# Routing the needed rows of two node tiles over the DMA engines in a sparse graph-convolution kernel

## The chip, the cores and the metric

The kernel runs on the 8 cores of one Trainium2 chip. Each core has its own engines: TensorE (PE, matrix products into PSUM), VectorE (DVE), ScalarE (ACT), GpSimd (POOL, which here also issues the indirect gathers), SyncE (SP, which issues the plain transfers), and 16 DMA engines. The time is the device time of one launch, that of the slowest core, in microseconds. The cores do not talk to each other; each works on its own 512 nodes.

## The reference

There are 4096 nodes with 256 features `x`, and a 0/1 adjacency matrix `adj` (4096 x 4096, float32) that is dense at low node numbers and thin at high ones. What is computed:

```python
h = maximum(layernorm(x), 0)
A = adj + eye(4096)
deg = A.sum(axis=1)
dinv = where(deg > 0, rsqrt(deg), 0)
A = A * dinv[:, None] * dinv[None, :]
hw = concatenate([h[:2048] @ weightr, h[2048:] @ weightd])
out = x + leaky_relu(A @ hw + bias, 0.01)
```

A core needs, of the 3584 nodes that are not its own, only those that one of its own nodes is joined to. For these it needs the features and the degree, and the degree is the sum of a row of 4096 numbers that no one has summed before: the whole row has to be read.

## The kernel before

**Tiles.** The nodes that are not the core's own are dealt into 28 tiles of 128, one node to a partition (lane). The core's columns of the adjacency matrix for all 32 tiles are loaded as plain transfers (`adjT`, 1 MB for four tiles). VectorE takes the maximum of each node's 512 columns (`find_needed`, line 356); where it is zero the node is not needed and its entry in the list `fetch` is set out of bounds, so that the gather skips that lane.

**Gathers.** POOL issues one indirect gather for each tile, in order. For tiles 0 to 23 a gathered row is the node's 256 features and its 4096 adjacency entries (17,408 bytes) into one of six ring slots. Tiles 24 to 27 are the direct tiles: their features are loaded early as a plain transfer, so only the 4096 entries are gathered (16,384 bytes), and tile 27 comes in three parts of columns. Gather t waits until its list is ready and until tile t - 6 has been consumed by VectorE and ScalarE. Which of the 16 DMA engines carries a lane's row is taken to follow from the lane: `engine_of(partition) = 8 * (partition // 64) + (partition // 4) % 8`, eight lanes to an engine. The host deals the nodes over the lanes by it, but which nodes are needed depends on the core's columns.

**What happens to a tile.** For each of tiles 0 to 23 ScalarE sums 2176 of the row's columns (line 267), VectorE sums the rest (line 368), takes mean and variance of the features and writes the rectified features to one of eight buffers `g`. In groups of two or four tiles VectorE adds the sums, inverts degree times variance (lines 389 to 392), ScalarE takes the root (line 280), VectorE makes the scale (lines 407 to 410) and ScalarE scales the features (line 288). TensorE then adds the tile to `z_ps` (line 600): half 0 collects tiles 0 to 13, half 1 tiles 14 to 23. VectorE takes each half out (`take_z`, line 522) and TensorE multiplies it with the weights (lines 626 and 633).

**Direct tiles.** These go the other way around: their rectified features are turned by TensorE (line 647), copied by ScalarE (line 296), multiplied with the weights (line 657) and copied back (line 300), all during tiles 4 to 12 of TensorE's loop and tiles 10 to 18 of ScalarE's. What is left for the end is the degree, the scale of the 128x256 block (line 458) and four products with the scaled columns (line 666).

**Order.** Each engine runs a list written out by hand and stalls on semaphores in it. Constants such as `SPREAD_AFTER`, `OWN_ADDS_AFTER` and `TURN_AFTER` say behind which tile of the engine's own loop a piece of other work stands; the engines are at different tiles at the same time, ScalarE and VectorE some six tiles ahead of TensorE. Behind tile 24's sums VectorE and ScalarE do the degree, root and scale of tile 24, then the same for 25, for 26, and at last for 27, whose degree is made at line 470. Three blocks of PSUM are shared: `y_ps` and `list_ps` hold temporary results until the outputs and products need them, `deg_ps` holds the column sums and then the turned features. `dinv_diag` is not used after line 616 has read it.

Of the kernel before, what the change touches and what calls it, by code (L numbers as in the profile page):

```python
# [11 lines left out]
ALU = mybir.AluOpType  # L12
# [26 lines left out]
GROUPS = ((0, 4), (4, 8)) + tuple((t, t + 2) for t in range(8, DIRECT[0], 2))  # L39
SCALED_AT = {6: (0, 1), 7: (2, 3), 10: (4, 5), 11: (6, 7), 12: (8, 9), 14: (10, 11)}  # L40
# [25 lines left out]
def build_program():  # L66
# [15 lines left out]
    with ExitStack() as ctx:  # L82
# [22 lines left out]
        warm = sb("warm", [P, 1])  # L105

# [37 lines left out]
        consts_in = sem("consts_in")  # L144
        got = [sem(f"got{s}") for s in range(RING)]
# [51 lines left out]
        turned_block = deg_ps[:, 0:C]  # L197
        weighed_block = list_ps[:, 0:C]
# [19 lines left out]
        def _(pool):  # L218
# [14 lines left out]

            pool.wait_ge(columns_in[OPEN_AT], 16)
            for t in range(OTHERS):
                pool.wait_ge(fetch_ready, t + 1)
# [21 lines left out]
        def _(act):  # L258
# [23 lines left out]
            def take_group_roots(i):  # L282
                take_roots(i + 1, *GROUPS[i])
# [7 lines left out]
            def direct_roots(n):  # L291
                take_roots(len(GROUPS) + n + 1, DIRECT[n], DIRECT[n] + 1)
# [37 lines left out]
            direct_roots(0)  # L330
            sum_tile(DIRECT[1])
            direct_roots(1)
# [12 lines left out]
        def _(dve):  # L345
# [19 lines left out]
            def sum_columns(t, a, b, total):  # L365
                half = (b - a) // 2
                left, right = columns(t, a, a + half), columns(t, a + half, b)
                return mark(nc.vector.scalar_tensor_tensor(out=left, in0=left, scalar=0.0, in1=right, op0=ALU.add,  # L368
                                                           op1=ALU.add, accum_out=total))
# [63 lines left out]

            def add_direct_sums(t):
# [14 lines left out]
            def scale_direct(n):  # L449
                t = DIRECT[n]  # L450
                one = slice(t, t + 1)
                dve.wait_ge(rooted, len(GROUPS) + n + 1)
# [85 lines left out]

            for t in range(DIRECT[0]):
# [48 lines left out]
        def _(pe):  # L588
# [172 lines left out]
```

## Time and profile before

| | |
|---|---|
| median of 3 runs | 159.75 us (159.26 to 159.97) |
| the profiled execution | 160.03 us |
| its slowest core (core 2), first to last instruction | 158.2 us |
| spans of cores 0 to 7 | 156.9, 153.6, 158.2, 155.1, 152.8, 155.0, 155.7, 153.6 us |
| busy on core 2: PE / DVE / ACT / POOL | 107.9 / 109.0 / 86.5 / 45.7 us |
| moved by DMA on core 2 | 45.74 MB, 289 GB/s over the span |

A core's span runs from its first to its last instruction, and a launch lasts as long as the slowest. A row of a time line gives start, duration, engine and line, the operation with out<-in and the number of instructions merged in it, and in square brackets how long its engine sat idle before it and what ended that. A float32 product of TensorE shows as two passes, so that the two products which add a tile to `z_ps` are four rows. The chain of waits is followed back from the last instruction to what released each step.

### The profile page before, as it was taken

The page shows a single profiled execution, that of the slowest core. Times are in us where ns is not written, and L with a number is a line of the kernel's source. Part 1 is how long each engine was busy: PE and PEld are TensorE (multiplying, and loading weights), DVE is VectorE, ACT ScalarE, POOL GpSimd, SP SyncE. Part 2 cuts the span into 40 slices and gives each one's busy share as a digit, 9 for nine tenths or more (in the row PEclk, how much of TensorE's full clock was granted, in tenths as well). Part 3 has the DMA queues.
Part 4 walks back from the last instruction along what each step waited for, and adds up shares of the span by engine and source line. Part 5 has one row for each costly group of instructions (what it writes and reads, how often), then busy time and mean ns, then how long its engine had stood idle before and what let it go on. Part 6 is the DMA issues. An engine that isn't in the chain of part 4 may idle for free.

```text
span 158.2 us, 1229 instructions; the slowest of 8 cores (152.8 to 158.2 us)
## 1 busy us (share of the span) xinstructions
PE 107.9 (68%) x290; PEld 47.2 (30%) x290; DVE 109.0 (69%) x329; ACT 86.5 (55%) x118; POOL 45.7 (29%) x44
## 2 busy tenths in 40 slices
PE   0002999999914000499297999989999994889460
PEld 0000121111104000243133555544564441358340
DVE  0499797991896383999900849725898847698763
ACT  8993000000776372984807789691496675634740
POOL 8992000671016222216310315220232570000000
PEclk9999999999996555579959999999999999999999
DMA  4999999999999999998999999999999999961003
GB/s 123 237 275 329 327 340 356 327 348 308 345 343 335 335 330 326 321 308 279 361 295 308 301 332 348 326 317 357 317 330 342 335 325 307 306 252 66 12 0 133
DMA packets 6137, 45.74 MB, mean 289 GB/s; under 512 B 2236, under 2 KB 2237, under 8 KB 3063
## 3 DMA queue, kind: packets, MB, share of 16 engines
q0 software_dynamic: 4256, 35.18, 66.6%
q1 hardware_dynamic: 1874, 10.49, 20.9%
q14 instruction: 5, 0.04, 0.1%
q8 instruction: 2, 0.03, 0.1%
HBM read 71.83 MB, written 0.52 MB: 457 GB/s over the span
## 4 chain that ended last, share of the span: by engine, by line
DMA 47%; ACT 21%; PE 15%; DVE 7%; issue 4%; SPq 2%; POOL 1%; POOLq 0%; DVEq 0%
DMA slots<-table,fetch 20%; ACT slots L267 15%; DMA adjT<-columns 14%; DMA slots<-last,fetch 13%; PE z_ps L600 10%; ACT g L288 4%; PE z_ps L622 3%; SPq L208 2%; PE list_ps L657 1%; DVE own_rows L582 1%; DVE own_rows L585 1%; ACT relu_turned L296 1%; DVE z_sb L522 1%; POOL slots L248 1%; ACT root L280 1%
## 5 line engine op out<-in xcount | busy, mean ns | idle before, releaser
L267 ACT ACTIVATE slots<-slots 128x2176 f32<-128x2176 f32 (+4 forms) x30 | 55.4, 1846 | 41.4 <-DMA slots<-table,fetch 37.8
L600 PE MATMUL z_ps<-adjT,g 128*128 128x512 f32 x96 | 46.2, 626 | 22.0 <-ACT g L288 22.0
L244 POOL DMA_INDIRECT slots<-table,fetch x24 | 25.8, 1077 | 74.8 <-ACT slots L267 43.2
L591 PE MATMUL deg_ps<-adjT,ones 128*1 128x512 f32 x64 | 29.0, 615 | 15.0 <-DMA adjT<-columns 15.0
L368 DVE SCALAR_TENSOR_TENSOR slots<-slots 128x960 f32<-128x960 f32 (+4 forms) x30 | 33.1, 1106 | 1.8 <-DMA slots<-direct_rows,fetch 1.8
L600 PEld LDWEIGHTS z_ps<-adjT,g 128*128 128x128 f32 x96 | 18.4, 198 | 44.0 <-ACT g L288 24.6
L382 DVE BATCH_NORM_STATS2 stats<-slots 128x6 f32<-128x256 f32 x24 | 10.1, 422 | 12.5 <-DMA slots<-table,fetch 12.5
L359 DVE TENSOR_REDUCE most<-adjT 128x4 f32<-128x2048 f32 x7 | 16.0, 2281 | 1.7 <-DMA adjT<-columns 1.6
L591 PEld LDWEIGHTS deg_ps<-adjT,ones 128*1 128x1 f32 x64 | 5.4, 86 | 37.6 <-issue 37.6
L288 ACT ACTIVATE g<-g,c 128x256 f32<-128x256 f32 x24 | 10.8, 498 | 3.7 <-DVE c L410 3.7
L262 ACT ACTIVATE slots<-ones 128x4352 f32<-128x4352 f32 x3 | 11.2, 3812 | 0.0
L232 POOL MEMSET slots<- 128x4352 f32 x3 | 11.0, 3714 | 0.0
L407 DVE TENSOR_TENSOR square<-root 128x2 f32<-128x2 f32 (+1 forms) x10 | 1.6, 160 | 11.9 <-ACT root L280 11.9
L374 DVE TENSOR_SCALAR g<-slots,meanvar 128x256 f32<-128x256 f32 x24 | 8.5, 353 | 0.9
L280 ACT ACTIVATE root<-inverse 128x2 f32<-128x2 f32 (+2 forms) x14 | 2.8, 197 | 10.7 <-DVE inverse L392 7.4
L622 PE MATMUL z_ps<-adjT,own_rows 128*128 128x512 f32 x16 | 8.4, 654 | 0.0
L666 PE MATMUL y_ps<-direct,adjT 128*128 128x256 f32 x16 | 4.3, 393 | 3.2 <-DVE direct L458 3.2
L248 POOL DMA_INDIRECT slots<-direct_rows,fetch x3 | 4.1, 1355 | 7.8 <-ACT slots L267 7.1
L488 DVE TENSOR_SCALAR own_rows<-xs,meanvar 128x256 f32<-128x256 f32 x4 | 6.0, 1548 | 0.0
L522 DVE TENSOR_TENSOR z_sb<-z_ps,dinv_row 128x512 f32<-128x512 f32 x4 | 2.6, 685 | 4.6 <-PE z_ps L600 4.6
L267 ACT ACTIVATION_READ_ACCUMULATOR slots<-slots 128x1 f32 x30 | 5.6, 188 | 0.0
L481 DVE BATCH_NORM_STATS2 stats<-xs 128x6 f32<-128x256 f32 x4 | 1.4, 414 | 6.0 <-DMA xs<-x_own 6.0
(82 smaller groups left out, 107.7 us busy)
## 6 DMA issues: line engine op xcount, KB each, us to landing
adjT<-columns SPq DMA_DIRECT2D x7, 1024.0 KB, 20.2
adjT<-own_columns SPq DMA_DIRECT2D x1, 1024.0 KB, 10.2
xs<-x_own SPq DMA_DIRECT2D x1, 512.0 KB, 5.2
direct<-x_direct SPq DMA_DIRECT2D x1, 512.0 KB, 6.9
w_sb<-weights SPq DMA_DIRECT2D x1, 512.0 KB
out<-own_rows SPq DMA_DIRECT2D x2, 256.0 KB, 2.1
slots<-table,fetch POOLq DMA_INDIRECT x24, 18.1
slots<-direct_rows,fetch POOLq DMA_INDIRECT x3, 20.0
```

The source lines that it names most:

```text
L232: nc.gpsimd.memset(slots[:, s, :], 0.0).then_inc(slot_cleared[s], 1)
L244: nc.gpsimd.indirect_dma_start(out=slots[:, t % RING, :], out_offset=None, in_=table[:, :], in_offset=at, bounds_check=DIRECT[0] * P - 1, ...
L262: nc.scalar.activation(slots[:, s, :], ones[:, 0:1].broadcast_to([P, ROW]), ACT.Copy, scale=0.0).then_inc(slot_cleared[s], 1)
L267: nc.scalar.activation(cols, cols, ACT.Copy, accum_out=total).then_inc(act_summed, 1)
L288: nc.scalar.activation(g[:, t % BUFS, :], g[:, t % BUFS, :], ACT.Copy, scale=c[:, t:t + 1]).then_inc(g_ready, 1)
L359: step(nc.vector.tensor_reduce(most[:, s], adjT[:, s, :], AX_X, ALU.max, apply_absolute_value=True))
L368: return mark(nc.vector.scalar_tensor_tensor(out=left, in0=left, scalar=0.0, in1=right, op0=ALU.add, op1=ALU.add, accum_out=total))
L374: return nc.vector.tensor_scalar(g[:, t % BUFS, :], x_rows(t), meanvar[:, t, 0:1], 0.0, ALU.subtract, ALU.max)
L382: read = mark(nc.vector.bn_stats(stats[:, t, :], x_rows(t)))
L591: ins = pe.matmul(colsum_ps, ones[:, 0:1], adjT[:, t, :], start=(first and t == t0), stop=(last and t == t1 - 1))
L600: ins = pe.matmul(z_ps[:, half, k, :], g[:, t % BUFS, k * P:(k + 1) * P], adjT[:, t, :], start=first, stop=last)
L622: pe.matmul(z_ps[:, o // OWN_HALF, k, :], g_own[:, o, k * P:(k + 1) * P], adjT[:, OTHERS + o, :], start=False, stop=False)
```

## The change

The needed rows of tiles 24 and 25 no longer go to their own lanes. On the chip, the kernel counts how many rows each DMA engine carries for all other tiles, ranks the needed nodes of the tile, ranks the 128 lanes by how full their engine would be (water filling: the r-th needed node goes to the r-th lowest place), and fetches each node into the lane of its rank. The lane map is a one-hot matrix. After the sums, TensorE multiplies them with that matrix, so that each sum returns to its node's lane. Tile 25 is routed after tile 24's rows are counted in.

The ranking is done by matrix products: TensorE's `compare_levels` and `rank_nodes` stand behind tiles 5 and 7 of its loop, VectorE's `rank_needed` and `make_route` behind tiles 12, 13 and 15 of its own. At the end tiles 24 and 25 are closed together as one group: sums, one-hot products, degrees, one root, scales. On TensorE the products of tile 24 with the columns move from before to behind the weighting of the second half.

```diff
+ROUTED = DIRECT[:2]
+CLOSED = GROUPS + ((ROUTED[0], ROUTED[-1] + 1),)
+ENGINES = 16
+LANES = P // ENGINES
+OFFSET = 2 * P
+NEEDS_AFTER = 12
+FIRST_ROUTE_AFTER = 13
+SECOND_ROUTE_AFTER = 15
+RANKS_AFTER = 5
+SECOND_LEVELS_AFTER = 7
...
+            nc.gpsimd.iota(engine_row, pattern=[[8, 2], [0, 2], [1, 8], [0, 4]], base=-NONE, channel_multiplier=0,
...
+                if t in ROUTED:
+                    pool.wait_ge(route_ready, ROUTED.index(t) + 1)
+                else:
+                    pool.wait_ge(fetch_ready, t + 1)
...
             sum_tile(DIRECT[0])
-            direct_roots(0)
             sum_tile(DIRECT[1])
-            direct_roots(1)
+            take_group_roots(len(GROUPS))
...
+            def make_route_tables():
+                dve.wait_ge(route_consts, 1)
+                nc.vector.tensor_tensor(dinv_diag[:, 2, :], engine_row, ident[:], ALU.mult)
+                step(nc.vector.tensor_tensor(dinv_diag[:, 3, :], order_row, ident[:], ALU.mult))
+                nc.vector.tensor_reduce(engine_col[:], dinv_diag[:, 2, :], AX_X, ALU.add)
+                step(nc.vector.tensor_reduce(order_col[:], dinv_diag[:, 3, :], AX_X, ALU.add))
+                nc.vector.tensor_scalar(same_engine[:], engine_row, engine_col[:], -1.0, ALU.is_equal, ALU.mult)
+                mark(nc.vector.tensor_scalar(tie_order[:], id_row[:, 0:ENGINES], engine_col[:], order_col[:],
+                                             ALU.is_ge, ALU.add))
+
+            def count_rows(n):
+                rows = rows_here[:, n:n + 1]
+                nc.vector.tensor_scalar(rows_wide[:], ones[:, 0:ENGINES], rows, None, ALU.mult)
+                nc.vector.tensor_scalar(rows_by_engine[:], id_row[:, 0:ENGINES], engine_col[:], rows, ALU.is_equal,
+                                        ALU.mult).then_inc(rows_counted, 1)
+
+            def rank_needed():
+                dve.wait_ge(dinv_row_made, 1)
+                step(nc.vector.tensor_scalar(most[:], picked[:], 0.0, None, ALU.is_lt))
+                rows = rows_here[:, 0:1]
+                step(nc.vector.tensor_reduce(rows, most[:, 0:ROUTED[0]], AX_X, ALU.add))
+                step(nc.vector.scalar_tensor_tensor(out=rows, in0=most[:, LAST - 1:LAST], scalar=rows,
+                                                    in1=most[:, LAST:], op0=ALU.add, op1=ALU.add))
+                count_rows(0)
+                for n, t in enumerate(ROUTED):
+                    nc.vector.tensor_scalar(dinv_diag[:, 2 + n, :], ranking[:], most[:, t:t + 1], None,
+                                            ALU.mult).then_inc(ranking_ready, 1)
+
+            def make_route(n):
+                t = ROUTED[n]
+                dve.wait_ge(ranks_made, 1)
+                dve.wait_ge(levels_made, n + 1)
+                step(nc.vector.tensor_scalar(lower[:], levels(n), float(LANES), float(2 * LANES), ALU.max, ALU.min))
+                step(nc.vector.tensor_reduce(place[:, n:n + 1], lower[:], AX_X, ALU.add))
+                step(nc.vector.tensor_scalar(lane_map(n), ranks[:, n * P:(n + 1) * P], place[:, n:n + 1], None,
+                                             ALU.is_equal))
+                step(nc.vector.tensor_tensor(dinv_diag[:, 2 + n, :], lane_map(n), id_row[:], ALU.mult))
+                step(nc.vector.tensor_reduce(source[:, n:n + 1], dinv_diag[:, 2 + n, :], AX_X, ALU.add))
+                nc.vector.tensor_scalar(fetch[:, t:t + 1], source[:, n:n + 1], float(NONE + n * P), None,
+                                        ALU.add).then_inc(route_ready, 1)
+                if n == 0:
+                    step(nc.vector.scalar_tensor_tensor(out=rows_here[:, 1:2], in0=source[:, 0:1], scalar=0.0,
+                                                        in1=rows_here[:, 0:1], op0=ALU.is_lt, op1=ALU.add))
+                    count_rows(1)
+
+            def take_returned():
+                s = slice(ROUTED[0], ROUTED[-1] + 1)
+                dve.wait_ge(returned, 1)
+                step(nc.vector.tensor_scalar(degree[:, s], routed_degrees, 1.0, None, ALU.add))
+                invert_degrees(s)
+
+            def scale_routed():
+                step(make_scales(len(CLOSED), *CLOSED[-1]))
+                dve.wait_ge(weighed_copied, len(ROUTED))
+                for n, t in enumerate(ROUTED):
+                    nc.vector.tensor_scalar(direct[:, n, :], direct[:, n, :], c[:, t:t + 1], None,
+                                            ALU.mult).then_inc(direct_ready, 1)
...
+            make_route_tables()
...
+                if t == NEEDS_AFTER:
+                    rank_needed()
+                if t == FIRST_ROUTE_AFTER:
+                    make_route(0)
+                if t == SECOND_ROUTE_AFTER:
+                    make_route(1)
...
             for n in range(2):
-                sum_direct(DIRECT[n])
-                if n == 1:
-                    take_z(1)
-                add_direct_sums(DIRECT[n])
-                invert_direct(DIRECT[n])
-                scale_direct(n)
+                sum_routed(DIRECT[n])
+            take_z(1)
+            take_returned()
+            scale_routed()
...
+            def rank_nodes():
+                pe.wait_ge(ranking_ready, len(ROUTED))
+                pe.matmul(ranks, ones[:], dinv_diag[:, 2:2 + len(ROUTED), :].rearrange("p n q -> p (n q)"),
+                          start=True, stop=True).then_inc(ranks_made, 1)
+
+            def compare_levels(n):
+                pe.wait_ge(rows_counted, n + 1)
+                pe.matmul(levels(n), same_engine[:], rows_wide[:], start=True, stop=False)
+                pe.matmul(levels(n), ones[:], rows_by_engine[:], start=False, stop=False)
+                pe.matmul(levels(n), ident[:], tie_order[:], start=False, stop=True).then_inc(levels_made, 1)
+
+            def return_sums():
+                pe.wait_ge(act_summed, ROUTED[-1] + 1)
+                pe.wait_ge(routed_summed, len(ROUTED))
+                pe.wait_ge(relu_turned_ready, len(DIRECT))
+                for n, t in enumerate(ROUTED):
+                    pe.matmul(routed_degrees[:, n:n + 1], lane_map(n), sum_dve[:, t:t + 1], start=True, stop=False)
+                    ins = pe.matmul(routed_degrees[:, n:n + 1], lane_map(n), sum_act[:, t:t + 1], start=False,
+                                    stop=True)
+                ins.then_inc(returned, 1)
...
+                if t == RANKS_AFTER:
+                    compare_levels(0)
+                    rank_nodes()
+                if t == SECOND_LEVELS_AFTER:
+                    compare_levels(1)
...
-            add_direct(0)
+            return_sums()
             weigh_second()
-            for n in range(1, len(DIRECT)):
+            for n in range(len(DIRECT)):
```

## Rows read from the trace of the kernel before

**Rows 1.** Spans and mean granted TensorE clock of the cores.
```profile
core 0: 156.9 us, clock 0.911
...
core 2: 158.2 us, clock 0.923
```

**Rows 2.** Chain of waits of core 2, its end (start us, us, what).
```profile
125.92 20.51 DMA slots<-last,fetch
...
149.70 0.17 DVE degree L470
```

**Rows 3.** DMA traffic of core 2 in 40 equal slices of the span.
```profile
GB/s 123 237 275 329 327 340 356 327 348 308 345 343 335 335 330 326 321 308 279 361 295 308 301 332 348 326 317 357 317 330 342 335 325 307 306 252 66 12 0 133
```

**Rows 4.** Chain of waits of core 0.
```profile
92.80 0.86 PE list_ps L657 x4
...
148.35 0.17 DVE degree L470
```

**Rows 5.** Chain of waits of core 7.
```profile
89.51 0.88 PE list_ps L657 x4
...
145.06 0.17 DVE degree L470
```

**Rows 6.** Time line of core 2's TensorE, 78 to 92 us.
```profile
78.21 2.83 PE L600 MATMUL z_ps<-adjT,g 128*128 128x512 f32 x4 [3.08 <-ACT g L288]
...
83.44 0.61 PE L647 MATMUL deg_ps<-ident,direct 128*128 128x128 f32 x4
83.89 1.88 PE L600 MATMUL z_ps<-adjT,g 128*128 128x512 f32 x4
86.92 1.98 PE L600 MATMUL z_ps<-adjT,g 128*128 128x512 f32 x4 [1.15 <-ACT g L288]
...
90.45 1.03 PE L657 MATMUL list_ps<-w_sb,relu_turned 128*128 128x256 f32 x4
91.32 0.61 PE L647 MATMUL deg_ps<-ident,direct 128*128 128x128 f32 x4
```

**Rows 7.** Core 2 by line and form: busy us, mean ns | idle before.
```profile
L455 DVE TENSOR_SCALAR square<-square,kept 128x1 f32<-128x1 f32 x4 | 1.1, 273 | 0.1
...
L507 DVE TENSOR_SCALAR dinv_diag<-ident,dinv_own 128x128 f32<-128x128 f32 x4 | 0.9, 292 | 0.0
```

**Rows 8.** Time line of core 2's VectorE, two of its waits.
```profile
40.15 0.43 DVE L382 BATCH_NORM_STATS2 stats<-slots 128x6 f32<-128x256 f32 x1 [3.55 <-DMA slots<-table,fetch]
...
108.56 1.29 DVE L522 TENSOR_TENSOR z_sb<-z_ps,dinv_row 128x512 f32<-128x512 f32 x2 [4.61 <-PE z_ps L600]
```

**Rows 9.** Time line of core 2, 90 to 98 us.
```profile
90.39 0.16 DVE L392 SCALAR_TENSOR_TENSOR inverse<-degree,inverse 128x2 f32<-128x2 f32 x1
...
91.52 0.37 ACT L300 COPY direct<-list_ps 128x256 f32<-128x256 f32 x1 [1.37 <-PE list_ps L657]
...
94.47 0.16 DVE L407 TENSOR_TENSOR square<-root 128x2 f32<-128x2 f32 x1 [2.03 <-ACT root L280]
...
95.20 1.03 PE L657 MATMUL list_ps<-w_sb,relu_turned 128*128 128x256 f32 x4
...
97.13 0.35 ACT L300 COPY direct<-list_ps 128x256 f32<-128x256 f32 x1
```

**Rows 10.** One stretch of core 2: length, PE busy, granted clock, DMA share, GB/s.
```profile
80.00:81.00 1.00, 1.00 (x3) 0.50 0.96 296
```

**Rows 11.** Time line of core 0's TensorE behind its wait.
```profile
79.70 3.78 PE L600 MATMUL z_ps<-adjT,g 128*128 128x512 f32 x4 [6.30 <-ACT g L288]
...
85.63 0.61 PE L647 MATMUL deg_ps<-ident,direct 128*128 128x128 f32 x4
```

**Rows 12.** Time line of core 3's TensorE behind its wait.
```profile
76.42 1.98 PE L600 MATMUL z_ps<-adjT,g 128*128 128x512 f32 x4 [3.08 <-ACT g L288]
```

**Rows 13.** Time line of core 0 at the end of the table tiles.
```profile
135.96 3.70 PE L600 MATMUL z_ps<-adjT,g 128*128 128x512 f32 x8 [1.43 <-ACT g L288]
...
143.94 1.48 DVE L368 SCALAR_TENSOR_TENSOR slots<-slots 128x1280 f32<-128x1280 f32 x1
```

More of the change, by code:

```diff
@@ L105, in build_program @@
         warm = sb("warm", [P, 1])
+        same_engine = sb("same_engine", [P, P])
+        ranking = sb("ranking", [P, P])
+        id_row = sb("id_row", [P, P])
+        tie_order = sb("tie_order", [P, ENGINES])
+        engine_col = sb("engine_col", [P, 1])
+        order_col = sb("order_col", [P, 1])
+        rows_here = sb("rows_here", [P, 2])
+        rows_wide = sb("rows_wide", [P, ENGINES])
+        rows_by_engine = sb("rows_by_engine", [P, ENGINES])
+        lower = sb("lower", [P, ENGINES])
+        place = sb("place", [P, len(ROUTED)])
+        source = sb("source", [P, len(ROUTED)])
         most = sb("most", [P, OTHERS])
@@ L144, in build_program @@
         consts_in = sem("consts_in")
+        route_consts = sem("route_consts")
+        ranking_ready = sem("ranking_ready")
+        ranks_made = sem("ranks_made")
+        rows_counted = sem("rows_counted")
+        levels_made = sem("levels_made")
+        route_ready = sem("route_ready")
+        routed_summed = sem("routed_summed")
+        returned = sem("returned")
         got = [sem(f"got{s}") for s in range(RING)]
@@ L197, in build_program, with levels, lane_map @@
         turned_block = deg_ps[:, 0:C]
+        engine_row, order_row = dinv_diag[:, 0, :], dinv_diag[:, 1, :]
+        ranks = y_ps[:, 1, 0:len(ROUTED) * P]
+        routed_degrees = deg_ps[:, 0:len(ROUTED)]
+        def levels(n):
+            return y_ps[:, 0, n * ENGINES:(n + 1) * ENGINES]
+        def lane_map(n):
+            return dinv_diag[:, n, :]
         weighed_block = list_ps[:, 0:C]
@@ L232, in _ @@
                 nc.gpsimd.memset(slots[:, s, :], 0.0).then_inc(slot_cleared[s], 1)
+            nc.gpsimd.iota(engine_row, pattern=[[8, 2], [0, 2], [1, 8], [0, 4]], base=-NONE, channel_multiplier=0,
+                           allow_small_or_imprecise_dtypes=True)
+            nc.gpsimd.iota(order_row, pattern=[[0, 2], [-4, 2], [0, 8], [-1, 4]], base=ENGINES - 1,
+                           channel_multiplier=0, allow_small_or_imprecise_dtypes=True)
+            nc.gpsimd.iota(id_row[:], pattern=[[1, P]], base=-NONE, channel_multiplier=0,
+                           allow_small_or_imprecise_dtypes=True)
+            nc.gpsimd.memset(ranking[:], -1.0).then_inc(pool_step, 1)
+            pool.wait_ge(pool_step, 2)
+            nc.gpsimd.affine_select(out=ranking[:], in_=ranking[:], compare_op=ALU.is_gt, fill=0.0, base=0,
+                                    pattern=[[1, P]], channel_multiplier=-1).then_inc(pool_step, 1)
+            pool.wait_ge(pool_step, 3)
+            nc.gpsimd.affine_select(out=ranking[:], in_=ranking[:], compare_op=ALU.not_equal, fill=float(OFFSET),
+                                    base=0, pattern=[[1, P]], channel_multiplier=-1).then_inc(route_consts, 1)
             pool.wait_ge(columns_in[OPEN_AT], 16)
             for t in range(OTHERS):
-                pool.wait_ge(fetch_ready, t + 1)
+                if t in ROUTED:
+                    pool.wait_ge(route_ready, ROUTED.index(t) + 1)
+                else:
+                    pool.wait_ge(fetch_ready, t + 1)
                 if t < RING:
@@ L282, in take_group_roots @@
             def take_group_roots(i):
-                take_roots(i + 1, *GROUPS[i])
+                take_roots(i + 1, *CLOSED[i])
             def scale_tiles(i, tiles):
@@ L291, in direct_roots @@
             def direct_roots(n):
-                take_roots(len(GROUPS) + n + 1, DIRECT[n], DIRECT[n] + 1)
+                take_roots(len(CLOSED) + n - 1, DIRECT[n], DIRECT[n] + 1)
             def copy_turned(n):
@@ L363, in find_needed, with add_halves, sum_columns @@
                                         ALU.add).then_inc(fetch_ready, CHUNK)
-            def sum_columns(t, a, b, total):
+            def add_halves(t, a, b, total):
                 half = (b - a) // 2
                 left, right = columns(t, a, a + half), columns(t, a + half, b)
-                return mark(nc.vector.scalar_tensor_tensor(out=left, in0=left, scalar=0.0, in1=right, op0=ALU.add,
-                                                           op1=ALU.add, accum_out=total))
+                return nc.vector.scalar_tensor_tensor(out=left, in0=left, scalar=0.0, in1=right, op0=ALU.add,
+                                                      op1=ALU.add, accum_out=total)
+            def sum_columns(t, a, b, total):
+                return mark(add_halves(t, a, b, total))
             def rectify(t):
@@ L432, in sum_direct, with sum_routed @@
                 sum_columns(t, DIRECT_ACT_COLS, N, sum_dve[:, t:t + 1])
+            def sum_routed(t):
+                dve.wait_ge(got[t % RING], arrived(t))
+                add_halves(t, DIRECT_ACT_COLS, N, sum_dve[:, t:t + 1]).then_inc(routed_summed, 1)
             def add_direct_sums(t):
```

2 lines of the change are left out of this document (1 added, 1 removed).

## The prediction, made before the changed kernel ran

> **What bounds the kernel now.** I read the spans of all cores first. The number that counts is the slowest core's: core 2, 158.2 us, with core 0 next at 156.9 [rows 1]; the program's own time is 160.03 us, 1.83 us outside the span.
>
> Then the chain of waits of core 2, from its end. It ends on the last node tile: the gather issued at 125.92 us lands 20.51 us later, and the sum of that tile's degrees (L470) comes at 149.70 [rows 2]. The traffic says why it lands late. It falls from about 330 GB/s to 252, 66 and 12 GB/s in three slices of 3.96 us [rows 3]: 0.33 x 3.96 = 1.3 MB that would take 3.96 us at 330 GB/s trickle for over 8 us. Some DMA engines have run out of rows and others have not. Counting needed rows in the reference's inputs, by the kernel's own rule for a lane's engine, core 2 asks one engine for 142 rows and has a mean of 127.7; this is the imbalance that the change addresses.
>
> But the second slowest core is not late for that reason. In the chains of cores 0 and 7 [rows 4, 5] the product of the first direct tile with the weights (L657) ends at 93.66 and 90.39 us, and L470 follows 54.69 and 54.67 us later. Two cores with different data and different DMA, the same interval to 0.02 us: from there on these cores follow one schedule of ScalarE, VectorE and TensorE and no transfer. On core 2 the same interval is 149.70 - 91.48 = 58.22 us [rows 2, 6], so its transfers cost it 3.5 us, and below that lies the schedule. Whatever lengthens the schedule lengthens every core at once; core 0 reaches it last. So I follow the schedule at the places where the change puts new instructions.
>
> **The change, part by part.**
>
> *Constants and tables.* POOL's new iotas and selects stand before its long wait for columns; VectorE's six table instructions (about 1.4 us by [rows 7]) fall into its 3.55 us wait ahead of the first tile [rows 8]. Zero; without that cover 1.4 us, once.
>
> *First stall of TensorE.* VectorE counts needed rows behind tile 12, but TensorE is told to use the counts directly behind its own tile 5, and its queue runs in order. On core 2 TensorE ends tile 5 at 83.89 + 1.88 = 85.77 [rows 6]. VectorE leaves the degree work of tile 12 about 0.08 us after 90.39 [rows 9]. The new work there: comparison and reduction, ordered, 0.2 us each; an ordered instruction with a scalar operand, 0.31 (0.27 and the hand-over) [rows 7]; two unordered ones, together about 0.4. The counts are there at 91.6. So TensorE waits 5.8 us where it waited 1.15 us. It then runs three small products, two passes each as its rows show, at 0.16 us a pass (four passes from 91.32 took 0.61) [rows 6], 0.95 us, and the ranking product, two passes at 0.22 (L657: four in 0.87), 0.43 us. The ranking operands, 128x128 at 0.29 [rows 7], are ready at 92.0 and hide behind the small products. Tile 6 starts at 93.0 instead of 86.92: +6.1 us. Nothing covers this: ScalarE sat idle 1.37 us for exactly the product (L657) that comes behind tile 6 [rows 9], so its sums of tile 13 and on are late by the whole. Bounds: counts at 91.3 and free products +4.5; counts at 92 and products at half clock +7.8.
>
> *The clock behind it.* After a wait of 3.08 us TensorE's granted clock on core 2 was 0.50 (1.2 of 2.4 GHz) [rows 10], and the eight passes from 78.21 to 83.44 took 5.23 us, against 3.53 from 86.92 to 90.45 [rows 6]: 1.7 lost. On core 0 a wait of 6.30 us was followed by 5.93 us, 2.4 lost [rows 11]. On core 3, 3.08 us of waiting cost nothing (1.98 us for four passes) [rows 12]. My wait of 5.8 us lies nearest to core 0's: I take +2.2, bounds 0 and 2.4. The Trainium skill (TensorE: Matmul & The Clock Gate, What's actually happening) says that the clock is at half rate by default and that only activity releases it. By that rule each stall would pay in full, 2.4 and 1.7, and the sum below would be 1.05 us more; core 3's row shows a wait that paid nothing.
>
> *Second stall.* Behind tile 7 TensorE wants counts that include the first routed tile; VectorE makes them behind tile 13. Let T be the end of TensorE's turn of the second direct tile, 91.93 before [rows 6]. VectorE is held by a root from ScalarE and starts at 94.47 = T + 2.54 [rows 9]; three steps at 0.2, so the route begins at T + 3.1. It is six ordered steps (0.2 to 0.33 each, 1.65 together with the store of the list) and the two counting ones, 0.4: counts at T + 5.15, small products done at T + 6.1. Tile 8 started at T + 1.55 before, so +4.55 us. ScalarE's copies behind it came at 97.13, when L657's four passes of 95.20 had ended at 96.07 and the turn's four at 96.52; the second copy, 0.26 us on, had some 0.85 us to spare [rows 9]: +3.7. Bounds 2.6 (steps at 0.2, passes half the price) and 5.0. TensorE waits 3.4 us here; waits as long lost 1.7 on core 2 and nothing on core 3, so +0.85 for the clock, bounds 0 and 1.7.
>
> *Second route.* 1.5 us on VectorE behind tile 15, in front of its wait of 4.61 us for TensorE [rows 8]: zero; it would cost 1.5 if TensorE were early, and TensorE is late.
>
> *The end.* On core 0 TensorE ends the table tiles at 135.96 + 3.70 = 139.66 [rows 13]. Then eight passes of the one-hot products, 1.3 us; VectorE's degree and three inversion steps, 0.8; ScalarE's root, 0.2; three scaling steps, 0.6; two multiplications of 128x256, 0.75. The sum of tile 26 can start at 143.35 where it started at 143.94 [rows 13], because the two tiles share one round trip: -0.6. Behind the one-hot products TensorE's queue holds the second half's weighting and three direct tiles, 40 passes at 0.22: to 149.7, about when the last tile is scaled. The bounds are -1.6 (passes of 0.05) and +1.0 (every hand-over late).
>
> Sum: 6.1 + 2.2 + 3.7 + 0.85 - 0.6 = +12.25 us on the schedule. Core 0: 156.9 + 12.25 = 169.15, and 1.83 outside the span makes 171.0 us against the profiled 160.03. The median of the runs, 159.75, lies 0.28 below the profiled one; I predict 170.7 us. All low bounds give +5.5 (164.0), all high ones +17.9 (176.3).
>
> **The rivals.** *The balance wins.* TensorE does not lose time at the two new waits, the engines end together, and core 2's last rows land near 138.4 + 4 = 142.4 us; core 0 sets the time by its schedule: 156.9 - 0.6 + 1.83 - 0.28 = 157.9 us, faster by 1.2%. For it: by the count the fullest engine of core 2 falls from 142 to 132 rows. Against it: the counts would have to be ready by about 87 us, and VectorE reaches tile 12's end at 90.4. It decides as long as the stalls cost the schedule less than 158.2 - 156.9 + 0.6 = 1.9 us. Chance 0.08.
>
> *The balance does nothing and the stalls cost nothing.* Rows are equal but the engines are not equally fast; core 2 stays at 158.2, and the time near 159.8. No row shows a packet's engine. The Trainium skill (DMA: Bandwidth & Descriptors, Latency and other measured facts) says that engines 7 and 15 are usually slower than the rest, which would leave such a tail; no row here can show it. Chance 0.03.
>
> *One stall only.* VectorE's second counts are early enough, and only 6.1 + 2.2 - 0.6 remain: 156.9 + 7.7 + 1.55 = 166.2, or 164 without the clock. Against it: the route behind tile 13 hangs on a root that ScalarE can only take after TensorE's own turn. Chance 0.07.
>
> *The gathers come late as well.* Each gather waits until a slot six tiles older is consumed, so late sums make late issues. If the last ones still took 20.51 us [rows 2] from an issue 12.85 us later, core 2's last rows would land at 159.3 and L470 come 3.3 us behind, at 162.6, against 148.35 + 12.25 = 160.6 on core 0: 172.7 us. Against it: most of the 20 us is queueing behind earlier gathers, which would be late too; an emptier queue is a shorter one. Chance 0.05.
>
> **How the numbers follow.** The two stalls, with transfers hidden: 0.77, by itself 166.5 to 174. The range for 8 in 10 reaches from 164, which takes in one stall and the low bounds, to 175; outside lie the two rivals without stalls, 0.11, and some 0.05 above. A run can tell about 0.5% from no change: faster 0.08, within 0.5% 0.03, slower 0.89.
>
> **What would show it.** TensorE's rows on any core: a wait of 5 to 6 us on VectorE ahead of the first small product behind tile 5, a second of 3 to 4 us behind tile 7, granted clock 0.50 in the stretch after at least the first. ScalarE's wait for L657's successor rises from 1.4 to 8 or 9 us. L657's end to L470 grows less than the whole, as the first stall lies before it: measured from the copy of the first turned tile to L470, the interval of every core grows by about 12 us and becomes the same on all of them. The traffic should thin out between the 95th and 115th microsecond and end more abruptly than 252, 66, 12. I am wrong if the counts stand ready when TensorE reaches tile 6, or if ScalarE does not wait there.

## The result, and the profile after

The changed kernel takes 171.67 us (median of 10 runs, 171.11 to 172.68) where the kernel before took 159.55 us (157.88 to 160.51) on the same chip: a ratio of 1.0771, 95% interval 1.0734 to 1.0808. It is slower by 12.1 us; 170.7 us had been forecast, and 171.67 lies in the range of 164 to 175. The profiled execution took 171.16 us. (Ratios leave disturbed executions out; for one kernel below, early, that leaves four of twelve, the median of its twelve is 158.42 us, and the execution in its trace, 157.58 us, is not one of the four.) Its spans (us, and the mean granted clock of TensorE):

```profile
core 0: 169.4 us, clock 0.899
core 1: 164.1 us, clock 0.906
...
core 4: 169.4 us, clock 0.888
```

Before, core 2 was alone at the end with 158.2 us [rows 1]. Now cores 0 and 4 share it, and core 1, the quickest, is slower than the slowest was. Everything has moved, not only the core with the late transfers. The page of core 4, granted clock in tenths and traffic in 40 slices of 4.2 us:

```profile
PEclk9999999999985556995975597599999999999999
...
GB/s 135 248 280 335 335 323 340 340 336 299 341 329 325 329 329 314 320 345 325 329 290 376 259 95 70 296 288 49 275 325 152 306 256 315 311 317 276 66 0 124
```

Two things differ from the line of before [rows 3]. In the middle, between the 97th and the 119th microsecond, the traffic falls to 95, 70 and 49 GB/s: few gathers are under way. And the granted clock falls to 0.5 again ahead of the holes, in the 22nd and 23rd slices and in the 26th. TensorE's time line of core 0 (start, length, idle time ahead and what ended it; L752 to L754 are the three small products of a comparison, L747 the ranking, L726 a tile's passes, L769 an own tile's, L804 the direct tile with the weights, L657 before):

```profile
85.40 1.88 PE L726 MATMUL z_ps<-adjT,g 128*128 128x512 f32 x4
93.26 0.61 PE L752 MATMUL y_ps<-rows_wide,same_engine 128*128 128x16 f32 x2 [5.97 <-DVE rows_by_engine L548]
...
94.56 1.20 PE L747 MATMUL y_ps<-dinv_diag,ones 128*128 128x256 f32 x2
95.56 3.03 PE L726 MATMUL z_ps<-adjT,g 128*128 128x512 f32 x4
98.42 1.88 PE L769 MATMUL z_ps<-adjT,own_rows 128*128 128x512 f32 x4
100.14 1.03 PE L804 MATMUL list_ps<-w_sb,relu_turned 128*128 128x256 f32 x4
...
101.45 1.88 PE L726 MATMUL z_ps<-adjT,g 128*128 128x512 f32 x4
106.81 0.40 PE L752 MATMUL y_ps<-rows_wide,same_engine 128*128 128x16 f32 x2 [3.48 <-DVE rows_by_engine L548]
...
107.50 3.19 PE L726 MATMUL z_ps<-adjT,g 128*128 128x512 f32 x4
110.49 1.54 PE L804 MATMUL list_ps<-w_sb,relu_turned 128*128 128x256 f32 x4
```

Tile 5 has run by 87.28, and TensorE stands 5.97 us until VectorE has counted; behind tile 7 it stands 3.48 us more. On cores 2 and 4 the two waits are the same to the last digit. Behind them TensorE works slowly: tile 6 takes 3.03 us and tile 8 3.19 us, against 1.88 for tile 5 and 7. Stretches of core 0 (length, busy time of PE, PEld, DVE, ACT and POOL with counts, granted clock, DMA share, GB/s):

```profile
88.00:93.00 5.00, 0.00 (x0) 0.00 (x0) 3.77 (x18) 3.67 (x7) 1.80 (x2) 0.80 0.87 270
93.30:95.50 2.20, 2.20 (x8) 2.08 (x9) 2.14 (x7) 0.00 (x0) 0.00 (x0) 0.50 0.94 328
95.60:97.00 1.40, 1.40 (x3) 0.63 (x2) 0.00 (x0) 0.00 (x0) 0.00 (x0) 0.50 0.85 323
107.60:109.60 2.00, 2.00 (x4) 0.77 (x4) 1.86 (x10) 0.00 (x0) 0.12 (x1) 0.62 0.90 287
```

The clock went down while TensorE stood, so the small products and most of tile 6 ran at 1.2 GHz. What waits behind this is ScalarE, whose copies of the turned (L353) and of the weighted direct tile (L357) mark the schedule:

```profile
85.60 0.37 ACT L353 COPY relu_turned<-deg_ps 128x256 f32<-128x256 f32 x1 [6.55 <-PE deg_ps L794]
101.20 0.37 ACT L357 COPY direct<-list_ps 128x256 f32<-128x256 f32 x1 [9.54 <-PE list_ps L804]
...
112.06 0.37 ACT L357 COPY direct<-list_ps 128x256 f32<-128x256 f32 x1 [5.15 <-PE list_ps L804]
```

ScalarE's wait for the first product was 1.37 us before [rows 9] and is 9.54 us now. While it stands it makes no sums, so slots come free late and gathers are issued late: on core 4 none between 89.32 and 103.18 us, and a single one, at 107.75, between 103.18 and 115.20. These are the two holes in the traffic. The end of the schedule, the last tile's degrees (L470 before), on core 0:

```profile
160.83 0.16 DVE L533 TENSOR_REDUCE degree<-last_sums 128x1 f32<-128x7 f32 x1
```

From the first copy of a turned tile (L353, 85.60) I measure to the four copies of weighted tiles (L357) and to this sum. These five intervals separate the terms: the first holds the first stall, the second both, and what lies between the fourth and the last is the end. Read in the same way from core 0 of the kernel before, the changed one and the eight variants introduced below (some have other line numbers), in us:

| kernel | 1st | 2nd | 3rd | 4th | last sum |
|---|---|---|---|---|---|
| before | 7.43 | 13.04 | 20.82 | 32.04 | 62.08 |
| changed | 15.60 | 26.46 | 34.43 | 45.64 | 75.23 |
| first_later | 7.43 | 18.26 | 26.26 | 37.47 | 66.95 |
| second_later | 15.55 | 21.17 | 30.53 | 41.74 | 70.46 |
| both_later | 7.43 | 13.27 | 22.41 | 33.62 | 62.36 |
| own_lanes | 15.71 | 26.57 | 34.54 | 45.75 | 74.49 |
| filled | 13.36 | 22.52 | 30.49 | 41.71 | 70.44 |
| first_by_one | 13.33 | 18.94 | 28.31 | 39.52 | 68.26 |
| early | 7.43 | 13.04 | 20.82 | 32.04 | 60.78 |
| early_own_lanes | 7.42 | 13.04 | 20.82 | 32.04 | 60.78 |

### The profile page after: what moved, and what is told of

It reads as the page before. It is cut to its first block, busy times and chain, and to the rows that moved or that the text cites. A ratio compares the mean times of both kernels' runs of the same rounds, so it can differ in the third digit from the quotient of the medians.

```text
span 169.4 us, 1301 instructions; the slowest of 8 cores (164.1 to 169.4 us)
## 1 busy us (share of the span) xinstructions
PE 117.0 (69%) x312; PEld 53.5 (32%) x312; DVE 114.5 (68%) x350; ACT 86.2 (51%) x117; POOL 48.8 (29%) x50
## 4 chain that ended last, share of the span: by engine, by line
DMA 44%; ACT 18%; PE 15%; DVE 10%; issue 6%; POOL 3%; SPq 2%; POOLq 0%; DVEq 0%
DMA slots<-table,fetch 20%; DMA adjT<-columns 13%; ACT slots L324 13%; DMA slots<-last,fetch 10%; PE z_ps L726 7%; ACT g L345 3%; PE z_ps L769 2%; POOL slots L301 2%; PE list_ps L804 2%; SPq L248 2%; DVE own_rows L708 1%; ACT relu_turned L353 1%; DVE own_rows L711 1%; PE deg_ps L794 1%; DVE z_sb L643 1%
## 5 line engine op out<-in xcount | busy, mean ns | idle before, releaser
L726 PE MATMUL z_ps<-adjT,g 128*128 128x512 f32 x96 | 50.6, 674 | 15.6 <-ACT g L345 15.6
L301 POOL DMA_INDIRECT slots<-table,fetch x24 | 26.3, 1094 | 86.6 <-ACT slots L324 48.2
L717 PE MATMUL deg_ps<-adjT,ones 128*1 128x512 f32 x64 | 29.5, 624 | 15.0 <-DMA adjT<-columns 15.0
L726 PEld LDWEIGHTS z_ps<-adjT,g 128*128 128x128 f32 x96 | 19.9, 215 | 38.1 <-issue 20.2
L357 ACT COPY direct<-list_ps 128x256 f32<-128x256 f32 x4 | 1.4, 360 | 17.0 <-PE list_ps L804 17.0
L769 PE MATMUL z_ps<-adjT,own_rows 128*128 128x512 f32 x16 | 8.1, 632 | 0.0
L752 PE MATMUL y_ps<-rows_wide,same_engine 128*128 128x16 f32 x4 | 1.2, 385 | 9.5 <-DVE rows_by_engine L548 9.5
L736 PE MATMUL deg_ps<-ones,deg_row 1*128 1x1 f32 x8 | 1.9, 350 | 6.7 <-ACT deg_row L373 6.7
```

The lines of the kernel that those rows point to most:

```text
L301: nc.gpsimd.indirect_dma_start(out=slots[:, t % RING, :], out_offset=None, in_=table[:, :], in_offset=at, bounds_check=DIRECT[0] * P - 1, ...
L717: ins = pe.matmul(colsum_ps, ones[:, 0:1], adjT[:, t, :], start=(first and t == t0), stop=(last and t == t1 - 1))
L726: ins = pe.matmul(z_ps[:, half, k, :], g[:, t % BUFS, k * P:(k + 1) * P], adjT[:, t, :], start=first, stop=last)
L769: pe.matmul(z_ps[:, o // OWN_HALF, k, :], g_own[:, o, k * P:(k + 1) * P], adjT[:, OTHERS + o, :], start=False, stop=False)
```

## The experiments

Theory A: TensorE's two waits in its ordered queue, with the lower clock behind them, cost their whole length on the schedule. Theory B: gathers issued late cost the time. Theory C: it is the new instructions themselves, wherever they stand. The first four kernels ran on one chip (before: 156.53 us, 17 runs), the other four on another (before: 156.53 us, 23 runs). Both have a lower time of before than the chip of the result, so ratios are compared and not times. What the first four texts expect in us refers to the chip of the result, and is read here against its 159.55 us.

**The first products two tiles later.**
```diff
-RANKS_AFTER = 5
+RANKS_AFTER = 7
```


> Only the ranking and the first level products move on TensorE, from behind tile 5 to behind tile 7, directly ahead of the second level products. Theory A (the two in-order waits of TensorE cost their whole length on the schedule): the first stall, some 8 us with its clock, is gone and the second stays, because its counts hang on VectorE's route behind tile 13; about 163 us, 161.5 to 165. Theory B (the gathers issued late are what costs, whatever TensorE does): time in proportion to how much of the traffic gap goes, no less than 167. Theory C (the new work on VectorE and the round trip of the sums cost it, not the waits): 170 or more.

Measured: 161.77 us, ratio 1.0347 (1.0299 to 1.0395), at the upper edge of what theory A gave (161.5 to 165 us, or 1.012 to 1.034).

**The second products two tiles later.**
```diff
-SECOND_LEVELS_AFTER = 7
+SECOND_LEVELS_AFTER = 9
```


> Only the second level products move, from behind tile 7 to behind tile 9. Theory A: the second stall, some 4.5 to 5 us with its clock, is gone and the first stays; about 166.7 us, 165.5 to 168. Theories B and C: 170 or more.

Measured: 164.59 us, ratio 1.0512 (1.0459 to 1.0564), inside what theory A gave (165.5 to 168 us, or 1.037 to 1.053).

**Both.**
```diff
-RANKS_AFTER = 5
-SECOND_LEVELS_AFTER = 7
+RANKS_AFTER = 7
+SECOND_LEVELS_AFTER = 9
```


> Both groups of products move two tiles on (behind tiles 7 and 9); nothing else changes. Theory A: no wait is left, the small products cost 0.5 to 1.5 us of the schedule, the tail gives some of it back and the balanced transfers take core 2 off the end: 158.0 to 160.5 us, about as fast as the kernel before. Theory B: 163 or more, as the gathers keep part of their gap. Theory C: 170 or more.

Measured: 156.09 us, ratio 0.9976 (0.9944 to 1.0008). With every instruction of the change still there, two constants take the whole loss away. The first stall alone costs 164.59 - 156.09 = 8.5 us, the second alone 161.77 - 156.09 = 5.7 us. The two are not terms of one sum: together they give 14.2 us, and the changed kernel lies only (1.0771 - 0.9976) x 156.53 = 12.4 above this one. With the first products moved the second wait is 2.39 us on core 0 and not 3.48, and the loss behind a wait differs from core to core. TensorE of core 6, both moved:

```profile
91.02 1.88 PE L726 MATMUL z_ps<-adjT,g 128*128 128x512 f32 x4
92.74 0.29 PE L752 MATMUL y_ps<-rows_wide,same_engine 128*128 128x16 f32 x2
...
93.33 0.68 PE L747 MATMUL y_ps<-dinv_diag,ones 128*128 128x256 f32 x2
93.84 1.88 PE L726 MATMUL z_ps<-adjT,g 128*128 128x512 f32 x4
```

No bracket, no wait: the counts are there first. The four products take 1.1 us at full clock. C falls as the main cause, but not to nothing: in the table the fourth copy comes 33.62 - 32.04 = 1.58 us later than before, and the end from there takes 28.74 us where it took 30.04. The new work costs 1.6 us and the joint closing of tiles 24 and 25 gives 1.3 back; it is the closing and not the lanes, as early_own_lanes, which closes jointly but does not route, has the same end on this core (60.78 - 32.04 = 28.74).

**Own lanes: the routing worked out, and not used.** The list goes to a buffer that nobody reads, tiles 24 and 25 are gathered in their own lanes, and the sums return through the identity. Their gathers still wait until the list has been worked out.
```diff
                 if t in ROUTED:
                     pool.wait_ge(route_ready, ROUTED.index(t) + 1)
-                else:
-                    pool.wait_ge(fetch_ready, t + 1)
+                pool.wait_ge(fetch_ready, t + 1)
...
-                nc.vector.tensor_scalar(fetch[:, t:t + 1], source[:, n:n + 1], ...
+                nc.vector.tensor_scalar(place[:, n:n + 1], source[:, n:n + 1], ...
...
-                    pe.matmul(routed_degrees[:, n:n + 1], lane_map(n), sum_dve[:, t:t + 1], ...
+                    pe.matmul(routed_degrees[:, n:n + 1], ident[:], sum_dve[:, t:t + 1], ...
```


> All of the routing is worked out and waited for, but tiles 24 and 25 are fetched into their own lanes and the sums come back through the identity. Theory A: transfers are hidden behind the late schedule, so the balance earns nothing here: 171 to 172.5 us. If the balance already pays in the changed kernel, taking it away costs up to 4 us: 173 to 176.

Measured: 169.2 us, ratio 1.0802 (1.0746 to 1.0857), beside the changed kernel's 1.0771 (1.0734 to 1.0808). The intervals overlap: inside the stalled schedule the balance earns nothing that can be told from zero. The run says nothing on theory B in the form that the routed gathers come late because they wait for their list, as they wait for it here too. The trace of the changed kernel does. On core 0 the second list is stored here, and the first routed gather issued:

```profile
118.55 0.15 DVE L573 TENSOR_SCALAR fetch<-source 128x1 uint32<-128x1 f32 x1
...
132.22 1.53 POOL L305 DMA_INDIRECT slots<-direct_rows,fetch  x1 [3.54 <-ACT slots L324]
```

The list is there 13.7 us earlier, and what releases the gather is ScalarE. That form of B falls. Gathers do come late, but behind ScalarE, which waits for TensorE: a consequence of A.

**Filled: work for TensorE while it waits.** Ten products that nobody reads, six ahead of the first wait and four ahead of the second.
```diff
+            def fill(count):
+                for _ in range(count):
+                    pe.matmul(list_ps[:], ones[:], adjT[:, OTHERS, :], start=True, stop=True)
...
                 if t == RANKS_AFTER:
+                    pe.wait_ge(dinv_row_ready, 1)
+                    fill(FILL_FIRST)
                     compare_levels(0)
...
                 if t == SECOND_LEVELS_AFTER:
+                    pe.wait_ge(weighed_copied, 1)
+                    fill(FILL_SECOND)
                     compare_levels(1)
```


> The changed kernel with ten products added that nobody reads (ones by 512 columns into a block that is free there): six behind tile 5 and four behind tile 7, ahead of the two waits, so that TensorE works through most of its 5.97 and 3.48 us instead of standing still. The waits' ends and all that follows stay. Theory A with the clock's share: the small products and the passes behind them run at full clock again, 2.5 to 4 us under the changed kernel, ratio to before 1.052 to 1.062. Rival: the clock plays no part and only the waits' length counts: same as the changed kernel, 1.07 to 1.08, or above it if the filling outlasts the waits.

Measured: 164.21 us, ratio 1.0473 (1.0402 to 1.0545), 3.0% under the changed kernel: more work on the engine that sets the time, and 4.7 us gained (0.030 of 156.53), more than the 2.5 to 4 us expected. On core 0 the fourth copy comes 45.64 - 41.71 = 3.93 us earlier, and the end behind it, which has small waits for transfers in the changed kernel, is 0.86 us shorter. TensorE of core 0 (L749 the filling, L758 the first small product, L728 a tile, L775 an own tile, L810 the product with the weights), and the granted clock of one stretch:

```profile
85.11 5.31 PE L749 MATMUL list_ps<-adjT,ones 128*128 128x512 f32 x12
91.25 0.40 PE L758 MATMUL y_ps<-rows_wide,same_engine 128*128 128x16 f32 x2 [0.82 <-DVE rows_by_engine L550]
...
91.94 0.68 PE L753 MATMUL y_ps<-dinv_diag,ones 128*128 128x256 f32 x2
92.45 1.88 PE L728 MATMUL z_ps<-adjT,g 128*128 128x512 f32 x4
94.17 1.88 PE L775 MATMUL z_ps<-adjT,own_rows 128*128 128x512 f32 x4
95.89 1.03 PE L810 MATMUL list_ps<-w_sb,relu_turned 128*128 128x256 f32 x4
```
```profile
92.50:94.00 1.50, 1.50 (x5) 0.72 (x4) 0.93 (x4) 0.00 (x0) 0.00 (x0) 1.00 1.14 389
```

The four products take 1.20 us instead of 2.30, and tile 6 with the own tile 3.44 instead of 4.58. The waits end where they did: the first small products start 7.66 us behind the first copy of a turned tile, and the second ones 5.61 us behind the first copy of a weighted tile, on core 0 of this kernel and of the changed one alike. All eight cores now have the same five intervals to 0.1 us. The rival (only the waits' length counts) falls.

**The first products one tile later.**
```diff
-RANKS_AFTER = 5
-SECOND_LEVELS_AFTER = 7
+RANKS_AFTER = 6
+SECOND_LEVELS_AFTER = 9
```


> The changed kernel with the first small products behind tile 6 instead of 5 and the second behind tile 9. Both waits moved later gave 156.1 and only the second moved 161.8, with the first wait 5.97 us long. With tile 6's passes ahead of it the first wait shrinks to 2.5 to 3.5 us. Theory A (a wait costs its own length, and the clock more behind a long one): 3 to 5 us above both moved later, ratio 1.015 to 1.03. Rival (any wait there upsets the order of ScalarE and VectorE, whatever its length): as with only the second moved, 1.03 to 1.04.

(That text has the two single moves exchanged: 161.8 us belongs to the first moved alone; with the first wait whole and the second moved it was 164.6, ratio 1.0512.) Measured: 162.82 us, ratio 1.0386 (1.0316 to 1.0455), 4.1% above both moved later, 6.4 us. The 3 to 5 us that theory A gave were too few. TensorE of core 0:

```profile
86.92 1.99 PE L726 MATMUL z_ps<-adjT,g 128*128 128x512 f32 x4 [1.15 <-ACT g L345]
91.75 0.40 PE L752 MATMUL y_ps<-rows_wide,same_engine 128*128 128x16 f32 x2 [2.84 <-DVE rows_by_engine L548]
...
92.95 3.51 PE L769 MATMUL z_ps<-adjT,own_rows 128*128 128x512 f32 x4
96.25 1.14 PE L804 MATMUL list_ps<-w_sb,relu_turned 128*128 128x256 f32 x4
```

The wait has halved, from 5.97 to 2.84 us, as expected, but the first copy is still 13.33 - 7.43 = 5.90 us late: 2.84 of waiting, 1.20 of products, 3.30 - 1.72 = 1.58 us because the own tile's passes run at the lower clock, and some 0.3 of hand-over. On core 3 the products too run at the lower clock, and there and on cores 1, 4 and 5 the copy is 7.5 us late. The wait shrank and the price of the clock did not. So the other reading, that ScalarE and VectorE are upset whatever the length, is not needed, though its figure (1.03 to 1.04) was met.

**Everything early.** The ranking and both choices of lanes move ahead of tile 0 on TensorE and behind tiles 2 to 4 on VectorE; the maps use two buffers that are free by then, and VectorE counts without its wait for `dinv_row_made`.
```diff
-NEEDS_AFTER = 12
-FIRST_ROUTE_AFTER = 13
-SECOND_ROUTE_AFTER = 15
-RANKS_AFTER = 5
-SECOND_LEVELS_AFTER = 7
+NEEDS_AFTER = 2
+FIRST_ROUTE_AFTER = 3
+SECOND_ROUTE_AFTER = 4
...
-            return dinv_diag[:, n, :]
+            return (ranking, same_engine)[n][:]
...
             turn_own_degrees()
+            compare_levels(0)
+            rank_nodes()
+            compare_levels(1)
```


> The changed kernel with the counting, the ranking and both choices of lanes moved ahead of tile 0 on TensorE, and behind tiles 2, 3 and 4 on VectorE, where the traces show both engines waiting for gathers (TensorE 13.8 us ahead of tile 0, VectorE 3.1 and 2.2 us). The one-hot maps are kept in the buffers of the ranking and engine masks, which are free by then. The routing is whole. Theory A (TensorE has no slack behind tile 0, so whatever is put there costs its length, and what is put ahead of it costs nothing): at or under both waits moved later, 0.98 to 0.998 of the kernel before. Theory D (the balance's own price is the joint closing of tiles 24 and 25 and the return at the end, not the place of the small products): no better than 0.998, as both_later. Theory E (more than one place is hurt by VectorE's some 6 us of new instructions wherever they stand): above 1.005.

**Everything early, own lanes.** The same with the edits of the own-lanes kernel above, and here the gathers of tiles 24 and 25 do not wait for the list (the text below says that they do):
```diff
-                if t in ROUTED:
-                    pool.wait_ge(route_ready, ROUTED.index(t) + 1)
-                else:
-                    pool.wait_ge(fetch_ready, t + 1)
+                pool.wait_ge(fetch_ready, t + 1)
```

> As the kernel with everything early, but tiles 24 and 25 are gathered in their own lanes again: the list of routed rows is made and waited for in the same places but written to a buffer that nobody reads, and the sums return through the identity. All instructions stay, only the spread of the rows over the lanes goes. What this is above the other is what the balance earns once its waits are gone. If the end is held by TensorE on every core (theory F), the two agree within 0.5%. If the core with the most rows still ends on its transfers (theory A with the balance worth something), this one is 1 to 3 us slower: 127.7 instead of 142 rows on the fullest transfer engine of core 2 took 2 to 4 us off its tail.

(In that text 127.7 is the mean over the engines; by the prediction's count the fullest one falls from 142 to 132, and no run had shown that this takes 2 to 4 us off.) Measured: early 1.0004 (0.9941 to 1.0066), with own lanes 1.0050 (1.0014 to 1.0086). The wait that one of them lacks plays no part: on core 0 of early the second list is stored at 61.36 us and the first routed gather issued at 116.96. TensorE of core 0, early:

```profile
57.43 0.61 PE L749 MATMUL y_ps<-rows_wide,same_engine 128*128 128x16 f32 x2 [2.23 <-DVE rows_by_engine L546]
...
64.93 9.20 PE L723 MATMUL z_ps<-adjT,g 128*128 128x512 f32 x16 [6.04 <-ACT g L343]
```

The second comparison is done more than 6 us before tile 0 can start, and the four intervals are those of before to the last digit: the new work costs nothing here, so theory E falls. The last sum comes at 60.78 us instead of 62.08, the 1.3 us of the joint closing, on cores 0, 6 and 7. What the spread of rows adds is seen on the cores that end on transfers. The interval to the last sum, in us, one execution of each kernel:

| core | 0 | 1 | 2 | 3 | 4 | 5 | 6 | 7 |
|---|---|---|---|---|---|---|---|---|
| early | 60.78 | 62.42 | 60.85 | 62.96 | 61.85 | 61.41 | 60.77 | 60.76 |
| early_own_lanes | 60.78 | 65.41 | 63.76 | 61.01 | 63.30 | 62.78 | 63.16 | 60.82 |

The routing shortens it by 1.4 to 3.0 us on five cores, changes nothing on cores 0 and 7, and on core 3 the interval is 1.95 us longer with it. Core 3 is the slowest of this execution of early (155.9 us), and of eight of its twelve, but of none of the twelve without the routing. So the balance helps most cores and not the one that then decides; that the routing itself delays core 3 is not shown.

How a late tile reaches the end of the time is seen on core 6 of early_own_lanes, its slowest core (156.5 us): ScalarE at tile 25, then TensorE, and the clock (L755 and L756 return the sums, L767 is the weighting of the second half):

```profile
137.09 1.48 ACT L319 ACTIVATE slots<-slots 128x1536 f32<-128x1536 f32 x1 [2.37 <-DMA slots<-direct_rows,fetch]
```
```profile
138.72 0.38 PE L755 MATMUL deg_ps<-sum_dve,ident 128*128 128x1 f32 x2 [2.12 <-ACT slots L319]
...
139.64 1.88 PE L767 MATMUL y_ps<-w_sb,z_sb 128*128 128x256 f32 x4
141.31 1.91 PE L767 MATMUL z_ps<-w_sb,z_sb 128*128 128x256 f32 x4
143.01 1.15 PE L767 MATMUL y_ps<-w_sb,z_sb 128*128 128x256 f32 x4
144.00 1.03 PE L767 MATMUL z_ps<-w_sb,z_sb 128*128 128x256 f32 x4
```
```profile
140.00:142.00 2.00, 2.00 (x6) 1.59 (x5) 1.55 (x9) 1.40 (x2) 0.00 (x0) 0.50 0.27 114
```

The joint closing puts all of TensorE's last products behind the sums of tile 25, one after another. Rows that land late make it wait, here 2.12 us, the clock falls, and eight passes take 3.37 us where core 2 of early, which does not wait, takes 1.81. Core 3 of early shows the same: a wait of 1.82 us, then 3.39 us for these passes. On core 1 of early_own_lanes a wait of 2.19 us was followed by no loss.

In the time of the slowest core the two kernels differ by 0.5%, with intervals that overlap, and the medians of all twelve executions stand the other way round (158.42 us with the routing, 157.32 without); theory F (no difference) is neither shown nor excluded. D, that the joint closing is the price, falls where nothing lands late: there it is a gain. None of the eight kernels is clearly faster than the one before.

## Why the time came out as forecast, and which steps missed

*What bounds it.* Right: one schedule, the same on all cores, set by TensorE, ScalarE and VectorE; filled shows it in five and early in four identical intervals on cores with different data.

*Constants and tables*: zero was forecast. Behind its six table instructions VectorE still stood waiting for the first gather on every core, 1.02 to 3.52 us, so they delay nothing there.

*First stall*: +6.1 forecast for the schedule at full clock. Filled's first copy is 13.36 - 7.43 = 5.93 us late. The changed kernel's wait was 5.97 instead of 5.8, and the products at full clock 1.20 instead of 1.38.

*The clock behind it*: +2.2 forecast. Changed less filled at the first copy: 15.60 - 13.36 = 2.24. The total was right on this core and its place half wrong: I had it all in the eight passes, where it is 4.58 - 3.44 = 1.14; the other 1.10 is the products, which ran at half clock themselves. That the figure of one old row fits is in part luck: over the cores the loss is 1.95 to 3.38 us, and core 4's is above the bound of 2.4.

*Second stall*: +3.7 forecast; filled gives 22.52 - 13.36 - 5.61 = 3.55, where 5.61 is 13.04 - 7.43 of before. The wait was 3.48 instead of 3.4. *Its clock*: +0.85 forecast, between two rows of which one paid and one did not. Measured (26.46 - 15.60) - (22.52 - 13.36) = 1.70, the upper bound, and the same on seven of the eight cores; core 4, where the second small products ran at half clock as well, lost 2.86. This term was mis-sized by half. The Trainium skill (TensorE: Matmul & The Clock Gate, What's actually happening) has the half rate as the default that only activity releases; by that the two stalls would pay 2.4 and 1.7, together 4.1, and the runs show 3.94 on core 0. I had weighed core 3's wait that paid nothing [rows 12] as half the cases, and here it was none.

*Second route*: zero forecast; from the second to the fourth copy the changed kernel takes 19.18 us and before 19.00.

*The end*: -0.6 forecast. On core 0 of the changed kernel (75.23 - 45.64) - (62.08 - 32.04) = -0.45; where nothing is late, in filled and early, -1.3, inside the bounds. The closing itself was undervalued by 0.7 us, and 0.86 of waits for transfers that the term did not have covers that here.

The sum: +12.25 forecast, +13.15 measured from the first turned tile on core 0 (5.93 + 2.24 + 3.55 + 1.70 + 0.18 - 0.45), of which the span shows 169.4 - 156.9 = 12.5, as that tile came 0.67 us earlier. That part of the closeness is luck too: how early this tile comes depends on the transfers ahead of it, and on core 3 it came 3.12 us later than before.

*What would show it.* The two waits, the clock and the holes in the traffic came as said; ScalarE's wait, 8 or 9 us in the forecast, is 9.24 to 10.67. One sign missed: the interval did not become the same on all cores. It is 74.2 to 75.9 us on seven and 78.0 on core 4, as the clock came back at different moments and small waits for transfers remained. Of the rivals, *The balance wins* needed counts at about 87 us on core 2; TensorE got them there at 92.15. Early met that condition, and even so won nothing that can be told from no change. Its premise, that the tail comes from DMA engines with too many rows, is shown by no run: no row has a packet's engine. *The gathers come late as well* put core 2's last sum at 162.6 us; it came at 159.04, as the last gather, issued at 139.75, took 16.02 us and not 20.51. *One stall only* is what first_later and second_later make: 1.035 and 1.051, on either side of the 166.2 / 159.75 = 1.040 given for the first stall alone; second_later is that case, and cost 1.1% more.

## What to carry to other kernels

Before adding a small step to an engine whose queue runs in order, write down when its operands are ready and when the engine gets there; a step that is 6 us early costs 8 us, and the same step two places later costs one. Look first for a stretch where that engine stands still anyway. And count a wait of TensorE as its length plus what slow clock may follow: here waits of 1.8 to 6 us were followed by anything from no loss (3.08 us [rows 12], 2.19 us on core 1 of early_own_lanes) to 3.4 us. If the order can't be changed, even useless products in the gap are a gain.

## What was not expected

The clock's price does not follow the wait's length. A wait of 2.84 us (first_by_one) cost 1.6 to 3.2 us of it, one of 3.48 us 1.70 to 2.86, one of 5.97 us 1.95 to 3.38. And a balance of rows that took up to 3.0 us off a core's tail moved the slowest of eight cores by nothing that can be told from zero. In the trace of early that is core 3, held by tile 25's rows and TensorE's clock behind them; why these rows land late on it, with the routing and not without, stays open.
